# Each head's 64 dimensions laid out contiguously in an attention block: wider moves of q and k, high parts first, and another order of tasks

## The chip, the core and the metric

The kernel runs on one core of a Trainium2 chip. The metric is the device time of one launch in microseconds (us). The kernel before takes 1213.8 us, the median of 3 runs (1212.59 to 1217.93).

## The reference

The input is x, 2048 tokens of 128 numbers. It goes through half a mixture-of-experts layer, an attention layer and half an experts layer again, with a layer norm ahead of each and a residual around each:

```
x = x + 0.5 * ffn(layernorm(x), controller, f1, bias, f2)
x = x + attn(layernorm(x), wq, w_kv_down, w_k_up, w_v_up, wo)
x = x + 0.5 * ffn(layernorm(x), controller, f1, bias, f2)
```

The attention is where the change lies. It has 16 heads of 64 dimensions, keys and values come from a latent of 64 numbers, q and k are rotated (rope), and the mask is causal:

```
def _rotate_half(x):
    d = x.shape[-1] // 2
    return jnp.concatenate([-x[..., d:], x[..., :d]], axis=-1)
q = jnp.einsum('bsd,qd->bsq', x, wq).reshape(B, S, H, D).transpose(0, 2, 1, 3)
kv_latent = jnp.einsum('bsd,ld->bsl', x, w_kv_down)
k = jnp.einsum('bsl,ql->bsq', kv_latent, w_k_up).reshape(B, S, H, D).transpose(0, 2, 1, 3)
v = jnp.einsum('bsl,ql->bsq', kv_latent, w_v_up).reshape(B, S, H, D).transpose(0, 2, 1, 3)
q = q * cos + _rotate_half(q) * sin
k = k * cos + _rotate_half(k) * sin
scores = jnp.einsum('bhsd,bhtd->bhst', q, k) / jnp.sqrt(jnp.float32(D))
scores = scores + causal[None, None]
probs = jax.nn.softmax(scores.astype(jnp.float32), axis=-1).astype(q.dtype)
out = jnp.einsum('bhst,bhtd->bhsd', probs, v)
```

The result goes through wo. All numbers are float32.

## The kernel before, in words

**Engines and order.** Every engine runs a list of instructions written out by hand, and semaphores order the lists. SyncE (SP) issues all transfers. The attention, which takes most of the time, walks over eight pairs of heads (`pair_steps`); pairs 1 to 6 are a hardware loop, pairs 0 and 7 are written out. A pair has four units, one for each block of 512 queries; unit b has 4b + 4 steps, one for each 128 keys that its queries may see, 40 steps in all.

**A step.** TensorE computes the transposed scores of both heads (`scores`, L852 with q and k, L854 with the rows that subtract each query's maximum, L858 the causal mask on a diagonal block). ScalarE takes the exps (`exps`, L1116), GpSimd adds them up (L556), and in each odd step TensorE multiplies two earlier steps' exps with the latents (`pv`, L835). The scores of step i+1 wait for the exps of step i, head by head.

**Tasks between steps.** All the rest of a pair hangs on the steps by a table, `PLAN`: for each unit and step, two lists of tasks, one ahead of the step's pv and one behind it. Each engine does its part of a task at that place of its own list:
- `proj blk kind`: TensorE projects q (kind 0) or k (kind 1) of a block for both heads (L769, three products of 512 columns, since numbers are carried as a high and a low part). ScalarE writes beside it the turned copy that the rotation needs (L1090).
- `split blk kind`: VectorE rotates (L1325, L1327, L1330), writes the high part (L1334) and the low part (L1336) into `parts`, and frees the PSUM banks with the last.
- SP then moves the parts into `q_sides` and `k_sides`, from which the matmuls read (`move_split`, L446).
- `max blk tt c`: a product of q and k (L779, mask L782) whose row maxima VectorE takes (L1343); `colmax` gathers them, `shift` turns them on TensorE (L791) and writes them negated into `q_sides` (L1098).
- `rowsum` (L818) sums the exps over partitions and VectorE inverts them (L1355); `outproj` projects the output of the block before (L805) and VectorE adds it to x (L1368).

Projections, maxima and out projections share two duos of PSUM banks in turn (`own_duo`): each waits until VectorE has freed the duo two uses back. Tasks of blocks 0 to 2 for the next pair stand in units 2 and 3 (`for_next`), those of block 3 in unit 1.

**The gate of a move.** SP moves block 3 of this pair and then blocks 0, 1 and 2 of the next one. A block may not be overwritten before unit 3 has read its keys, so q's move waits until the scores of step 4 blk + 3 of unit 3 are done (`scores_ready`), and each kind waits until its low part is written (`duo_free`). A max of the block waits for all its moves (`qk_ready`).

**Layout.** The 128 partitions hold the two heads' dimensions in quarters: first half of head 0, first half of head 1, second half of head 0, second half of head 1. So the turned copy swaps the two halves of 64 partitions, while each move takes 32 partitions to the place where the matmul wants a head's 64 dimensions together.

Of the kernel before, what the change touches and what calls it, by code (L numbers as in the profile page):

```python
# [60 lines left out]

# [3 lines left out]

# [4 lines left out]

# [114 lines left out]
def outproj_of(blk):  # L185
    return next(at for at, t in in_order(blk + 1) if t[0] == "outproj")
# [66 lines left out]
def macaron_kernel(nc, x_in, wq, w_kv_down, w_k_up, w_v_up, wo, controller, f1, bias, f2,  # L253
                   rope_cos, rope_sin, tie, out):
    persistent, ffn_memory, attn_memory = ExitStack(), ExitStack(), ExitStack()
    with persistent:
# [123 lines left out]
        QK_DMAS = 16  # L380
        WQK_DMAS = 8
# [7 lines left out]
        def _(sp):  # L389
# [6 lines left out]
            for to in range(4):  # L396
                h, part = to % 2, to // 2
                rows, of = slice(32 * to, 32 * to + 32), slice(64 * h + 32 * part, 64 * h + 32 * part + 32)
                sp.dma_start(wq_nat[rows, :, :], wq.rearrange("(a p) d -> p a d", p=P)[of, :, :]
                             ).then_inc(attn_w_loaded, 16)  # L400
                sp.dma_start(wk_nat[rows, :, :], w_k_up.rearrange("(a p) l -> p a l", p=P)[of, :, :]
                             ).then_inc(attn_w_loaded, 16)
# [14 lines left out]
            for b in range(NC):  # L417
                cols = slice(512 * b, 512 * b + 512)
                sp.dma_start(cos_sb[:, cols], rope_cos[:, cols]).then_inc(rope_loaded[b], 16)
                for to in range(4):  # L420
                    of = 32 * (2 * (to % 2) + to // 2)
                    sp.dma_start(sin_sb[32 * to:32 * to + 32, cols], rope_sin[of:of + 32, cols]
                                 ).then_inc(rope_loaded[b], 16)

            def move_split(blk, pair):

                cols = slice(512 * blk, 512 * blk + 512)
                for kind in range(2):
                    at, p = proj_of(blk, kind, pair)
                    sp.wait_ge(duo_free[duo_turn(at, p)], same_duo_before(at, p) + 1)  # L430
                    if kind == 0:

                        wait(sp, scores_ready, 2 * (STEPS * pair - 16 + 4 * (blk + 1)))
                    for h in range(2):
                        other = 64 - 64 * h
                        for part in range(2):
                            of = slice(64 * part + 32 * h, 64 * part + 32 * h + 32)
                            to = slice(64 * h + 32 * part, 64 * h + 32 * part + 32)
                            across = slice(other + 32 * part, other + 32 * part + 32)
# [1019 lines left out]
```

## Time and profile before

| what | time or share |
|---|---|
| median of 3 runs | 1213.8 us |
| the profiled execution, its own time | 1222.77 us |
| its span, first to last instruction | 1220.8 us |
| TensorE busy | 1086.3 us, 89% |
| VectorE busy | 777.6 us, 64% |
| GpSimd busy | 639.9 us, 52% |
| ScalarE busy | 538.6 us, 44% |
| mean granted TensorE clock | 0.942 of full |

The profiled execution took 9.0 us longer than the median. Shares are means over stages with different limits, so the stretches of one pair say more than this table. Times within a trace are in us from the start of the span. A matmul's end is modelled, and matmuls overlap, so that the start of the next one says more than the duration. Behind an instruction, in brackets, stands how long its engine was idle before it and what ended that.

### The profile page before, as it was taken

How to read it: one execution, taken by the hardware profiler on the slowest of the kernel's cores; microseconds unless marked ns; L12 is line 12 of the kernel's file. 1: busy time of each engine (PE TensorE's matmuls, PEld its weight loads, DVE VectorE, ACT ScalarE, POOL GpSimd, SP SyncE). 2: the span in 40 equal slices, each digit the busy share in tenths (PEclk: the TensorE clock that was granted, in tenths of full speed). 3: DMA queues.
4: the chain of work that ended last, by engine and by line, in shares of the span. 5: the costliest groups of instructions: out<-in, count | busy, mean ns of one | idle time of the engine just before them, and what ended most of it. 6: DMA issues, size and time to landing. Idle time of an engine off the chain costs nothing.

```text
span 1220.8 us, 18986 instructions
## 1 busy us (share of the span) xinstructions
PE 1086.3 (89%) x6334; PEld 668.1 (55%) x6334; DVE 777.6 (64%) x1251; ACT 538.6 (44%) x1026; POOL 639.9 (52%) x339
## 2 busy tenths in 40 slices
PE   4786699899989999899989998999899989998857
PEld 3575455556555655466536654665466555555436
DVE  8568576556755676567555756476647664774575
ACT  3643244443354435343444454344434444335644
POOL 3312146564566456645664566455754666465720
PEclk9795599998998999999999999999989999998999
DMA  7023320242024101411041204220422033200211
GB/s 228 2 70 75 81 52 1 56 100 52 1 53 99 39 18 31 110 30 35 12 111 32 52 0 103 51 52 0 100 55 52 0 80 75 52 1 1 94 46 35
DMA packets 44522, 65.21 MB, mean 53 GB/s; under 512 B 11104, under 2 KB 16448, under 8 KB 44224
## 3 DMA queue, kind: packets, MB, share of 16 engines
q1 hardware_dynamic: 44480, 64.65, 21.9%
q8 instruction: 26, 0.43, 0.1%
q14 instruction: 16, 0.13, 0.0%
HBM read 13.24 MB, written 1.05 MB: 12 GB/s over the span
## 4 chain that ended last, share of the span: by engine, by line
PE 68%; DVE 12%; SPq 8%; ACT 5%; issue 4%; DMA 3%; POOL 1%; ACTq 0%; DVEq 0%; POOLq 0%
PE psum L835 17%; PE psum L779 11%; PE psum L852 10%; PE psum L854 8%; SPq L446 8%; PE psum L818 5%; DVE row_max L1343 4%; PE psum L769 3%; PE psum L805 3%; PE psum L708 2%; DMA k_sides<-parts 2%; PE psum L858 1%; PE psum L782 1%; ACT probs L1116 1%; PE psum L791 1%
## 5 line engine op out<-in xcount | busy, mean ns | idle before, releaser
L556 POOL TENSOR_TENSOR rowacc<-probs,rowacc 128x1024 f32<-128x1024 f32 (+3 forms) x264 | 521.4, 1975 | 253.8 <-ACT probs L1116 245.1
L1116 ACT ACTIVATE probs<-psum 128x512 f32<-128x512 f32 (+3 forms) x640 | 314.8, 530 | 484.4 <-PE psum L854 309.6
L1343 DVE TENSOR_REDUCE row_max<-psum 128x2 f32<-128x1024 f32 (+3 forms) x320 | 330.5, 1062 | 200.8 <-PE psum L782 103.0
L835 PE MATMUL psum<-probs,latent 128*64 128x512 f32 (+3 forms) x1280 | 278.8, 557 | 0.0
L852 PE MATMUL psum<-q_sides,k_sides 128*128 128x512 f32 (+3 forms) x640 | 264.9, 414 | 14.1 <-ACT probs L1116 12.9
L779 PE MATMUL psum<-k_sides,q_sides 128*128 128x512 f32 (+3 forms) x640 | 221.5, 428 | 54.6 <-DMA k_sides<-parts 33.0
L854 PE MATMUL psum<-q_sides,k_sides 128*128 128x512 f32 (+3 forms) x640 | 237.2, 371 | 0.0
L779 PEld LDWEIGHTS psum<-k_sides,q_sides 128*128 128x128 f32 x640 | 115.9, 201 | 124.7 <-issue 71.4
L852 PEld LDWEIGHTS psum<-q_sides,k_sides 128*128 128x128 f32 x640 | 124.1, 194 | 106.2 <-issue 46.4
L835 PEld LDWEIGHTS psum<-probs,latent 128*64 128x64 f32 x1280 | 79.9, 140 | 124.5 <-issue 99.9
L854 PEld LDWEIGHTS psum<-q_sides,k_sides 128*128 128x128 f32 x640 | 123.4, 193 | 13.5 <-issue 0.7
L556 POOL TENSOR_TENSOR rowacc<-probs 128x1024 f32<-128x1024 f32 x24 | 57.2, 2384 | 130.9 <-ACT probs L1116 130.9
L1325 DVE TENSOR_TENSOR rope_a<-psum,cos_sb 128x512 f32<-128x512 f32 x64 | 45.2, 706 | 89.9 <-ACT psum L1090 88.9
L1090 ACT COPY psum<-psum 64x512 f32<-64x512 f32 x128 | 71.4, 558 | 52.5 <-PE psum L769 49.8
L1368 DVE SCALAR_TENSOR_TENSOR x_sb<-psum,rinv,x_sb 128x128 f32<-128x128 f32 x256 | 71.9, 344 | 10.9 <-PE psum L805 9.8
L818 PEld LDWEIGHTS psum<-ones_col,rowacc 128*128 128x128 f32 x512 | 61.8, 194 | 3.8 <-ACT q_sides L1098 2.1
L818 PE MATMUL psum<-ones_col,rowacc 128*128 128x1 f32 x512 | 60.8, 248 | 1.5 <-ACT q_sides L1098 1.3
L782 PE MATMUL psum<-causal_bf,ident_bf 128*128 128x128 bf16 x256 | 60.2, 240 | 0.0
L858 PE MATMUL psum<-causalT_bf,ident_bf 128*128 128x128 bf16 x256 | 59.8, 234 | 0.0
L1330 DVE TENSOR_TENSOR psum<-psum,rope_a 128x512 f32<-128x512 f32 x64 | 44.8, 700 | 7.0 <-DVE psum L1327 0.5
L556 POOL TENSOR_TENSOR rowacc<-probs,zero_col 128x1024 f32<-128x1024 f32 x8 | 15.1, 1892 | 60.9 <-ACT probs L1116 60.9
L1334 DVE CAST parts<-psum 128x512 fp32r<-128x512 f32 x64 | 44.3, 692 | 3.4
(110 smaller groups left out, 1001.6 us busy)
## 6 DMA issues: line engine op xcount, KB each, us to landing
q_sides<-parts SPq DMA_DIRECT2D x128, 128.0 KB, 2.4
k_sides<-parts SPq DMA_DIRECT2D x128, 128.0 KB, 2.4
q_sides<-parts SPq DMA_DIRECT2D x128, 64.0 KB, 2.0
k_sides<-parts SPq DMA_DIRECT2D x128, 64.0 KB, 2.0
f_sb<-in_L_ffn_f_dram SPq DMA_DIRECT2D x2, 2048.0 KB, 8.9
x_sb<-in_L_attn_x_dram SPq DMA_DIRECT2D x4, 256.0 KB, 3.7
cos_sb<-in_rope_cos_dram SPq DMA_DIRECT2D x4, 256.0 KB, 3.1
sin_sb<-in_rope_sin_dram SPq DMA_DIRECT2D x16, 64.0 KB, 2.8
```

The source lines that it names most:

```text
L446: sp.dma_start(at_.bitcast(F32), of_.bitcast(F32)).then_inc(qk_ready[blk], 16)
L556: nc.gpsimd.tensor_tensor(acc, slot[:, :, q0:512], before, ALU.add).then_inc(acc_done, 1)
L779: last = nc.tensor.matmul(psum[:, bank + 1 - h, 0:n], q_split[:, h, q0:q0 + P], k_twice[:, h, 512 * c:512 * c + n], start=True, stop=c < blk)
L782: last = nc.tensor.matmul(psum[:, bank + 1 - h, n - P:n], ident_bf[:, :], causal_bf[:, :], start=False, stop=True)
L818: last = nc.tensor.matmul(psum[:, 7, TPC * h + tt:TPC * h + tt + 1], rowacc[:, b % 2, h, P * tt:P * tt + P], ones_col[:, :], start=True, s ...
L835: last = nc.tensor.matmul(psum[64 * h:64 * h + 64, 6, q0:512], latent[:, i, :], probs[:, (UNIT_START[b] + i) % 4, h, q0:512], start=i == 0 ...
L852: nc.tensor.matmul(psum[:, h, q0:512], k_twice[:, h, keys], q_split[:, h, cols], start=True, stop=False)
L854: done = nc.tensor.matmul(psum[:, h, q0:512], k_ones[:, h, keys], q_shift[:, h, cols], start=False, stop=i < 4 * b)
L858: done = nc.tensor.matmul(psum[:, h, q0:q0 + P], ident_bf[:, :], causalT_bf[:, :], start=False, stop=True)
L1116: nc.scalar.activation(probs[:, (UNIT_START[b] + i) % 4, h, q0:512], psum[:, h, q0:512], ACT.Exp, scale=DH ** -0.5).then_inc(exp_done, 1)
L1343: nc.vector.reduce_max(row_max[:, :, tt, blk % 2, c:c + 1], psum[:, 2 + 2 * turn:4 + 2 * turn, 0:n], AX_X).then_inc(duo_free[turn], 1)
L1368: added = nc.vector.scalar_tensor_tensor(out=tok, in0=psum[:, 2 + 2 * turn + h, P * tt:P * tt + P], scalar=rinv[:, TPC * h + tt:TPC * h + ...
```

## The change

The two heads' dimensions now lie contiguously in the partitions: head 0 in 0 to 63, head 1 in 64 to 127. The weights and the sines are therefore loaded whole (2 loads in place of 8 for wq and w_k_up, 1 in place of 4 for each block of sines). The rotation's partner now lies 32 partitions away, so ScalarE's turned copy takes four copies of 32 partitions. A move takes the 64 partitions of a head, four moves a kind in place of eight. The two that need only the high part wait for it alone (`hi_ready`), and are issued ahead of the two that need the low part. VectorE's reciprocal waits for its own sums of the block before. The table `PLAN` is another one; two lines of it stand below.

```diff
-    [("", ""), ("split 0 0", "proj 1 0, split 0 1"), ("rowsum", "split 1 0"), ("outproj", "proj 1 1"), ("", ""),
+    [("", "proj 0 1"), ("", "proj 1 0"), ("split 0 0, split 0 1", "rowsum, split 1 0, outproj"), ("proj 1 1", ""),
...
-        QK_DMAS = 16
-        WQK_DMAS = 8
+        QK_DMAS = 8
+        WQK_DMAS = 2
...
-                for to in range(4):
-                    of = 32 * (2 * (to % 2) + to // 2)
-                    sp.dma_start(sin_sb[32 * to:32 * to + 32, cols], rope_sin[of:of + 32, cols]
-                                 ).then_inc(rope_loaded[b], 16)
+                sp.dma_start(sin_sb[:, cols], rope_sin[:, cols]).then_inc(rope_loaded[b], 16)
...
                 for kind in range(2):
                     at, p = proj_of(blk, kind, pair)
+                    sp.wait_ge(hi_ready, 8 * pair + 2 * blk + kind + 1)
+                    if kind == 0:
+
+                        wait(sp, scores_ready, 2 * (STEPS * pair - 16 + 4 * (blk + 1)))
+                    rows = [slice(64 * h, 64 * h + 64) for h in range(2)]
+                    for h in range(2):
+                        h_part = hi[rows[h], blk % 2, kind, :]
+                        to, of = ((q_sides[rows[h], :, h, cols], h_part.unsqueeze(1).broadcast_to([64, 2, 512]))
+                                  if kind == 0 else (k_twice[rows[1 - h], h, cols], h_part))
+                        sp.dma_start(to.bitcast(F32), of.bitcast(F32)).then_inc(qk_ready[blk], 16)
                     sp.wait_ge(duo_free[duo_turn(at, p)], same_duo_before(at, p) + 1)
-                    if kind == 0:
-
-                        wait(sp, scores_ready, 2 * (STEPS * pair - 16 + 4 * (blk + 1)))
                     for h in range(2):
-                        other = 64 - 64 * h
-                        for part in range(2):
-                            of = slice(64 * part + 32 * h, 64 * part + 32 * h + 32)
-                            to = slice(64 * h + 32 * part, 64 * h + 32 * part + 32)
-                            across = slice(other + 32 * part, other + 32 * part + 32)
-                            h_part, l_part = hi[of, blk % 2, kind, :], lo[of, blk % 2, kind, :]
-                            places = ([(q_sides[to, :, h, cols], h_part.unsqueeze(1).broadcast_to([32, 2, 512])),
-                                       (q_split[across, h, cols], l_part)] if kind == 0 else
-                                      [(k_sides[to, :, h, cols], parts[of, blk % 2, kind, :, :]),
-                                       (k_twice[across, h, cols], h_part)])
-                            for at_, of_ in places:
-                                sp.dma_start(at_.bitcast(F32), of_.bitcast(F32)).then_inc(qk_ready[blk], 16)
+                        to, of = ((q_split[rows[1 - h], h, cols], lo[rows[h], blk % 2, kind, :]) if kind == 0 else
+                                  (k_sides[rows[h], :, h, cols], parts[rows[h], blk % 2, kind, :, :]))
+                        sp.dma_start(to.bitcast(F32), of.bitcast(F32)).then_inc(qk_ready[blk], 16)
...
-                    for part in range(2):
-                        to, of = slice(64 * part, 64 * part + 64), slice(64 - 64 * part, 128 - 64 * part)
-                        nc.scalar.copy(psum[to, bank + 1, :], psum[of, bank, :]).then_inc(turned_ready, 1)
+                    for to in range(0, P, 32):
+                        of = to + 32 if to % 64 == 0 else to - 32
+                        nc.scalar.copy(psum[to:to + 32, bank + 1, :], psum[of:of + 32, bank, :]).then_inc(turned_ready, 1)
...
                     dve.wait_ge(rowsum_mm, before + 1)
+                    if not (isinstance(p, int) and p == 0 and b == 1):
+                        last, in_pair = (outproj_of(b - 2), p) if b > 0 else (outproj_of(2), p - 1)
+                        dve.wait_ge(duo_free[duo_turn(last, in_pair)], same_duo_before(last, in_pair) + 1)
                     nc.vector.reciprocal(rinv[:, :], psum[:, 7, 0:8]).then_inc(rinv_ready, 1)
```

TensorE before, loop, unit 3, from the pv products of step 1 to the fourth projection in step 3 (L835 pv, L769 projection, L852 and L854 scores, L818 row sum, L805 out projection; L224 and the register rows are bookkeeping):

```order
L835 MATMUL psum<-probs,latent 64x128 x2
...
L769 MATMUL psum<-xT_lo,w_hi 128x512
L224 ISA
...
L854 MATMUL psum<-q_sides,k_sides 128x512
L812 REGISTER_ALU
L818 MATMUL psum<-ones_col,rowacc 128x1 x8
...
L805 MATMUL psum<-w_out,o_sb 128x128 x8
L835 MATMUL psum<-probs,latent 64x512 x4
L224 REGISTER_ALU
L769 MATMUL psum<-xT_hi,w_hi 128x512
```

The same place in the changed kernel (L826 pv, L760 projection, L843 and L845 scores, L809 row sum, L796 out projection):

```order
L826 MATMUL psum<-probs,latent 64x128 x2
...
L760 MATMUL psum<-xT_lo,w_hi 128x512
L225 ISA
...
L809 MATMUL psum<-ones_col,rowacc 128x1 x8
L796 MATMUL psum<-w_out,o_sb 128x128 x8
L225 ISA
...
L845 MATMUL psum<-q_sides,k_sides 128x512
L225 REGISTER_ALU
L760 MATMUL psum<-xT_hi,w_hi 128x512
L760 MATMUL psum<-xT_hi,w_lo 128x512
L760 MATMUL psum<-xT_lo,w_hi 128x512
L826 MATMUL psum<-probs,latent 64x512 x4
```

The out projection stood behind the scores of step 3 and now stands straight behind the row sum in step 2, ahead of those scores; the fourth projection stood behind the long pv products of step 3 and now stands ahead of them. The second projection of block 0, which was in step 10 of unit 2, is in step 0 of this unit, ahead of this piece.

SP before, loop, the first five of the eight moves of one kind of one block (L446):

```order
L446 DMA q_sides<-parts 32x2x512
L446 DMA q_sides<-parts 32x512
L446 DMA q_sides<-parts 32x2x512
L446 DMA q_sides<-parts 32x512
L446 DMA q_sides<-parts 32x2x512
```

The changed kernel, both kinds of one block (L432 the two moves of high parts, L437 the two with low parts):

```order
L432 DMA q_sides<-parts 64x2x512 x2
L433 ISA
L437 DMA q_sides<-parts 64x512 x2
L423 REGISTER_ALU
L432 DMA k_sides<-parts 64x512 x2
L437 DMA k_sides<-parts 64x2x512 x2
```

Before, eight moves of a kind alternate between two sizes, 64 KB and 128 KB; now there are two of 256 KB and two of 128 KB a kind, grouped by what they wait for.

## Rows read from the trace of the kernel before

**Rows 1.** Units 3, 0, 2, 1: us, busy PE PEld DVE ACT POOL, clock, DMA share, GB/s

```profile
725.10:776.50 51.40, 45.60 (x226) 24.82 (x225) 28.66 (x45) 22.57 (x43) 32.59 (x16) 0.97 0.40 92
776.50:790.30 13.80, 13.59 (x89) 9.46 (x88) 7.87 (x15) 5.01 (x11) 5.71 (x4) 0.88 0.00 0
688.60:725.10 36.50, 35.21 (x186) 20.86 (x184) 24.79 (x37) 16.26 (x32) 22.50 (x11) 1.00 0.00 0
790.30:814.70 24.40, 23.63 (x137) 14.62 (x135) 18.27 (x27) 11.56 (x24) 13.33 (x7) 1.00 0.28 65
```

**Rows 2.** Waits of TensorE in one pair: total us, times, longest

```profile
PE psum L779 <- DMA k_sides<-parts: 4.5, 2, 2.5
PE psum L779 <- DVE row_max L1343: 1.6, 4, 0.5
PE psum L852 <- ACT probs L1116: 1.3, 3, 0.8
```

**Rows 3.** Timeline of TensorE, unit 3: start us, us, instruction

```profile
732.75 0.40 PE L854 MATMUL psum<-q_sides,k_sides 128*128 128x512 f32 x1
...
738.79 0.50 PE L852 MATMUL psum<-q_sides,k_sides 128*128 128x512 f32 x1 [0.82 <-ACT probs L1116]
...
745.03 0.33 PE L779 MATMUL psum<-k_sides,q_sides 128*128 128x128 f32 x1 [2.00 <-DMA k_sides<-parts]
...
760.01 0.73 PE L779 MATMUL psum<-k_sides,q_sides 128*128 128x512 f32 x2 [2.54 <-DMA k_sides<-parts]
```

**Rows 4.** Timeline of SP's queue, moves of blocks 0 and 1

```profile
733.17 5.18 SPq L446 DMA_DIRECT2D q_sides<-parts  x8
738.40 5.18 SPq L446 DMA_DIRECT2D k_sides<-parts  x8
747.91 5.18 SPq L446 DMA_DIRECT2D q_sides<-parts  x8
```

**Rows 5.** Busy time by stretch: behind a gate, behind a wait, end of unit 0

```profile
738.40:743.50 5.10, 4.24 (x16) 1.75 (x16) 3.23 (x5) 2.84 (x6) 4.05 (x2) 1.00 0.66 153
761.70:764.80 3.10, 3.10 (x9) 0.70 (x8) 0.31 (x1) 0.64 (x2) 2.30 (x1) 0.50 0.43 97
785.50:789.70 4.20, 4.20 (x25) 2.39 (x24) 3.32 (x9) 0.00 (x0) 0.69 (x1) 0.61 0.00 0
```

**Rows 6.** Timeline of SP's queue, the load of the cosines

```profile
78.89 0.42 SPq L419 DMA_DIRECT2D cos_sb<-in_rope_cos_dram  x1
```

**Rows 7.** DMA issues: count, KB each, median us to landing

```profile
k_sides<-parts SPq DMA_DIRECT2D x128, 128.0 KB, 2.4
q_sides<-parts SPq DMA_DIRECT2D x128, 64.0 KB, 2.0
...
cos_sb<-in_rope_cos_dram SPq DMA_DIRECT2D x4, 256.0 KB, 3.1
```

**Rows 8.** Timeline of ScalarE, start of unit 3

```profile
725.92 1.08 ACT L1116 ACTIVATE probs<-psum 128x512 f32<-128x512 f32 x2 [1.37 <-PE psum L854]
...
728.65 0.59 ACT L1104 COPY o_sb<-psum 128x512 f32<-128x512 f32 x1 [0.21 <-PE psum L835]
729.53 1.14 ACT L1090 COPY psum<-psum 64x512 f32<-64x512 f32 x2 [0.30 <-PE psum L769]
```

**Rows 9.** Timeline of TensorE, unit 3: pv, row sum, out projection

```profile
727.73 0.87 PE L835 MATMUL psum<-probs,latent 128*64 128x256 f32 x8
...
730.25 1.84 PE L818 MATMUL psum<-ones_col,rowacc 128*128 128x1 f32 x16
...
733.07 1.16 PE L805 MATMUL psum<-w_out,o_sb 64*128 64x128 f32 x16
...
739.97 1.94 PE L835 MATMUL psum<-probs,latent 128*64 128x512 f32 x8
```

**Rows 10.** Timeline of VectorE: first and last of a split's five instructions

```profile
732.47 0.69 DVE L1325 TENSOR_TENSOR rope_a<-psum,cos_sb 128x512 f32<-128x512 f32 x1
...
735.33 0.69 DVE L1336 TENSOR_TENSOR parts<-psum,parts 128x512 fp32r<-128x512 f32 x1
```

More of the change, by code:

```diff
@@ L394, in _ @@
             sp.dma_start(bias_nat[:, :], bias.rearrange("e s f -> e (s f)")).then_inc(consts_loaded, 16)
-            for to in range(4):
[L397 to L402, printed above, removed]
+            sp.dma_start(wq_nat[:, :, :], wq.rearrange("(a p) d -> p a d", p=P)).then_inc(attn_w_loaded, 16)
+            sp.dma_start(wk_nat[:, :, :], w_k_up.rearrange("(a p) l -> p a l", p=P)).then_inc(attn_w_loaded, 16)
             sp.dma_start(wv_nat[:, :, :], w_v_up.rearrange("(a p) l -> p a l", p=P)).then_inc(attn_w_loaded, 16)
@@ L419, in _ @@
                 sp.dma_start(cos_sb[:, cols], rope_cos[:, cols]).then_inc(rope_loaded[b], 16)
-                for to in range(4):
-                    of = 32 * (2 * (to % 2) + to // 2)
-                    sp.dma_start(sin_sb[32 * to:32 * to + 32, cols], rope_sin[of:of + 32, cols]
-                                 ).then_inc(rope_loaded[b], 16)
+                sp.dma_start(sin_sb[:, cols], rope_sin[:, cols]).then_inc(rope_loaded[b], 16)
             def move_split(blk, pair):
@@ L429, in move_split @@
                     at, p = proj_of(blk, kind, pair)
-                    sp.wait_ge(duo_free[duo_turn(at, p)], same_duo_before(at, p) + 1)
+                    sp.wait_ge(hi_ready, 8 * pair + 2 * blk + kind + 1)
                     if kind == 0:
                         wait(sp, scores_ready, 2 * (STEPS * pair - 16 + 4 * (blk + 1)))
+                    rows = [slice(64 * h, 64 * h + 64) for h in range(2)]
                     for h in range(2):
-                        other = 64 - 64 * h
-                        for part in range(2):
-                            of = slice(64 * part + 32 * h, 64 * part + 32 * h + 32)
-                            to = slice(64 * h + 32 * part, 64 * h + 32 * part + 32)
-                            across = slice(other + 32 * part, other + 32 * part + 32)
-                            h_part, l_part = hi[of, blk % 2, kind, :], lo[of, blk % 2, kind, :]
-                            places = ([(q_sides[to, :, h, cols], h_part.unsqueeze(1).broadcast_to([32, 2, 512])),
-                                       (q_split[across, h, cols], l_part)] if kind == 0 else
-                                      [(k_sides[to, :, h, cols], parts[of, blk % 2, kind, :, :]),
-                                       (k_twice[across, h, cols], h_part)])
-                            for at_, of_ in places:
-                                sp.dma_start(at_.bitcast(F32), of_.bitcast(F32)).then_inc(qk_ready[blk], 16)
+                        h_part = hi[rows[h], blk % 2, kind, :]
+                        to, of = ((q_sides[rows[h], :, h, cols], h_part.unsqueeze(1).broadcast_to([64, 2, 512]))
+                                  if kind == 0 else (k_twice[rows[1 - h], h, cols], h_part))
+                        sp.dma_start(to.bitcast(F32), of.bitcast(F32)).then_inc(qk_ready[blk], 16)
+                    sp.wait_ge(duo_free[duo_turn(at, p)], same_duo_before(at, p) + 1)
+                    for h in range(2):
+                        to, of = ((q_split[rows[1 - h], h, cols], lo[rows[h], blk % 2, kind, :]) if kind == 0 else
+                                  (k_sides[rows[h], :, h, cols], parts[rows[h], blk % 2, kind, :, :]))
+                        sp.dma_start(to.bitcast(F32), of.bitcast(F32)).then_inc(qk_ready[blk], 16)
             def pair_moves(p, last):
@@ L1322, in task @@
                     if isinstance(p, int) and p <= 0:
-                        dve.wait_ge(rope_loaded[blk], 80)
-                    dve.wait_ge(turned_ready, 2 * (n + 1))
+                        dve.wait_ge(rope_loaded[blk], 32)
+                    dve.wait_ge(turned_ready, 4 * (n + 1))
                     nc.vector.tensor_tensor(rope_a[:, kind, :], straight, cos_sb[:, cols], ALU.mult
```

25 rows, old and new, of the table PLAN are left out of this document.

## The prediction

> **What bounds the kernel now.** I read the engines by stretch first. The attention runs eight head pairs, and a pair of the middle loop takes 126.1 us. In one pair (units 3, 0, 2 and 1 of it, cut at the first scores of each), TensorE is idle for 51.4 - 45.6 = 5.8 us of unit 3, 0.2 of unit 0, 1.3 of unit 2 and 0.8 of unit 1, about 8 us in all [rows 1]. So TensorE bounds the pair, and what can be won is its idle time and the time that it spends at half clock. The waits of TensorE in a pair say on whom: the moves of k (4.5 us, twice a pair) and VectorE's maxima (1.6 us); exps come third [rows 2]. The timeline of TensorE shows where: in unit 3, 2.00 us ahead of the first max of block 0 and 2.54 us ahead of the first max of block 1 [rows 3]. The queue's rows show why. A block's moves may start only when unit 3 has read the old block, which for block 0 is the end of the scores of step 3 (732.75 + 0.40 = 733.15). The queue starts at 733.17, issues eight moves of q in 5.18 us and eight of k in 5.18 us, and the max starts at 745.03, 11.9 us after the gate [rows 3, 4]. The issue is the bound there: the DMA engines are busy for 0.66 of the time while it runs, at 153 GB/s [rows 5]. After the second wait TensorE runs at 0.50 of its clock for 3.1 us (level 1.2 GHz), and at the end of unit 0, after no long wait, at 0.61 for 4.2 us: 1.55 and 1.6 us lost a pair [rows 5].
>
> **Moves.** One move takes 5.18 / 8 = 0.65 us to issue [rows 4]. A load of 128 rows was issued in 0.42 us [rows 6], so rows don't make an issue longer, and four moves in place of eight take 2.6 us. The gated blocks 0 and 1 have both kinds ready, so eight issues take 5.2 us after the gate in place of 10.4. A move of 64 KB lands after 2.0 us and one of 128 KB after 2.4 [rows 7]: 0.4 us for 64 KB. The largest becomes 256 KB, and no row shows such a move inside the chip: 2.4 if width costs nothing, 3.2 by that slope, 3.1 for a load of 256 KB from HBM [rows 7]; I take 3.2. The block then lands 5.2 + 3.2 = 8.4 us after its gate. The bounds: 5.2 + 2.4 = 7.6 if nothing queues, and 1.57 MB at 153 GB/s + 2.0 = 12.3 if the transfers go no faster than now [rows 5, 7].
>
> When does TensorE arrive? For block 0 it took 743.03 - 733.15 = 9.9 us from gate to wait [rows 3]. Of this the new order takes out the out projection (1.16, now ahead of the gate) and a wait of 0.82 on exps, and puts in 1.7 and 0.3 us (below): 9.9 us again. For block 1 it took from 747.9 to 757.5 (760.01 - 2.54), 9.6 us [rows 3, 4], and the work in between is the same but for one max of nearly the same size. Both arrive over 1 us after the moves have landed. **So 2.0 + 2.5 = 4.5 us of waiting go, and with the second the 1.55 us at half clock.** Sending the high parts ahead helps little here, as both parts are long written when the gate opens.
>
> **Copies.** Each projection is turned by four copies of 32 rows in place of two of 64. Two took 1.14 us [rows 8], and the copy of 128 rows beside them 0.59, so rows don't count and each costs 0.57: 2.28 us a projection. ScalarE has room by share (22.6 us busy of unit 3's 51.4 [rows 1]), so the 8 x 1.14 = 9.1 us a pair cost nothing where TensorE has 3.0 us of work (2.28, 0.15 to start, 0.6 for half of the exps) between a projection's end and the scores that need the next step's exps. An odd step brings two pv products of 1.94 us [rows 9] and 1.1 us of scores (741.91 to 743.03 [rows 3, 9]), which is just that. Three places have less:
> - unit 1, step 0: step 1 has lost its row sum, and holds 1.1 us of scores and 0.8 of short pv products (0.87 for a like pair [rows 9]): TensorE waits 1.1 us;
> - unit 3, steps 0 to 3. The second projection of block 0 now stands in step 0. ScalarE ends the exps of step 0 at 1.9 us from the unit's start (727.0 less 725.1), then four copies to 4.2, exps to 5.3, the copy of the output (0.59) to 5.9, four copies to 8.2 [rows 1, 8]. VectorE's split takes 735.33 + 0.69 - 732.47 = 3.55 us [rows 10], so q of block 1 is free of its bank at 11.8. TensorE has scores 2 at 4.8 (0.2 us late), the row sum (1.84) to 7.7, waits 0.2 for the other split, out projection 1.16 [rows 9] and scores 3 to 10.2. Its next projection wants the bank freed at 11.8: **a new wait of 1.7 us**, where 0 stood before;
> - after that projection the scores of step 5 wait about 0.3.
>
> The old waits on exps, 1.3 us in three [rows 2], 0.82 of it behind the fourth projection [rows 3], become 0.2 + 0.3: -0.8, with the 0.2 for the other split -0.6.
>
> **Maxima.** One max moves from unit 2 to unit 0, one to unit 1. In unit 2 VectorE has 14 in place of 15, spread wider, and of its 1.3 us of idle time I leave 0.4: -0.9. In unit 1 the maxima of block 2 come behind the second split, and the step 6 pair waits for their reduces, 0.75 us; the old 0.8 of idle time there goes: about 0. With the 1.1 from the copies, units 1 and 2 together are +0.2. The added wait ahead of the reciprocal is for VectorE's own sums one block earlier; what is queued behind it (split, sums) is there in any case: 0, bound 0.1.
>
> **Sum.** Unit 3: -4.5 - 1.55 - 0.6 + 1.7 = -4.95, about -4.9, in the seven pairs that prepare a next one: -34. Units 1 and 2: +0.2 x 8 = +2. The opening has 1 us more of copies on its path and no longer 5.2 us of issue for each kind in a row; bounds -2 and +1, I take 0. The fewer loads at the start are issued while the first matmuls wait for layer norms, not for weights: 0. In all -32 us. The profiled execution took 1222.8 (its span 1220.8), so 1191; the median of the runs, 1213.8, is 9.0 lower: **1182 us**. Below 0.5% (1207.7 to 1219.9 is "within") a measurement of this kernel can't tell a difference from none.
>
> **Rivals.**
> A. *The copies become the bound.* Every projection costs TensorE its 1.14 us, as ScalarE takes the next exps only after the copies: +9.1 a pair, less the 6.0 won by the moves and the clock, +3.1 x 7 = +22: 1236. It decides from the point where TensorE's own work behind a projection is under 3.0 us. For it: the 0.82 us wait stands right behind a projection with one step of scores behind it [rows 3]. Against it: five of eight places have a long pv in between.
> B. *The moves transfer no faster.* Twice the size at 153 GB/s lands at 12.3 us: waits of 2.4 and 2.7 us stay, with the 1.55 of half clock, and against -4.9 that is +1.8 x 7: +13, with units 1 and 2 +15, 1229. For it: no row has a 64-row move. Against it: the engines are only 0.66 busy while issue is the bound [rows 5]. The Trainium skill (SBUF — State Buffer, section on Door 1, the DMA port swizzle) says that 64 rows reach no more ports than 32, so that a wider move gains no bandwidth; by it this rival is the outcome if two moves in flight don't lie on both halves. The moves of the two heads lie on different halves, and no run here shows a move alone.
> C. *Half clock comes back in unit 3.* Row sum, out projection and a wait of 1.7 us now stand close together. The end of unit 0, row sum and out projection among short scores, runs at 0.61 today [rows 5]; a stretch like it costs +1.6 x 7 = +11: 1193. Against it: a wait of 2.00 us ahead of block 0's max is followed by no loss. [...]
> D. *More goes.* With the row sum next to long pv in unit 0, its half clock goes too (-1.6 x 8 = -13): 1169.
> E. *An exchange.* The wait for the bank in unit 3 grows to the 4.5 that goes (each split 1 us later than I have it, through ScalarE's queue), and the clock falls there: 1213, no change.
>
> **Chances.** Forecast 0.47, C 0.16, D 0.10, A 0.07, B 0.07, E 0.13. The forecast's own range is 1170 to 1200 (landing 7.6 to 10, waits 0.7 off either way). Faster by over 0.5% (forecast, C, D and the lower part of E): 0.75; within: 0.12; slower (A, B): 0.13. The range 1164 to 1215 leaves out A, B and the edges.
>
> **What would show it.** Right: no wait for a DMA above 0.5 us ahead of block 0's and block 1's first max; eight issues within 5.5 us of each gate and landing near 8.4; copies of 0.57 us, four a projection; a wait of 1.5 to 2 us of the fourth projection in unit 3 on VectorE's split; pair length near 121.3 us. Wrong: waits on moves that stay (B), waits of scores on exps above 3 us a pair (A), a granted clock under 0.95 in unit 3 (C).

## The result and the profile after

The changed kernel takes 1160.97 us, the median of four runs (1157.78 to 1163.44), against 1213.19 (1212.24 to 1217.93): a ratio of 0.956 (95% interval 0.953 to 0.960; such intervals stand in brackets below). The forecast was 1182 with a range of 1164 to 1215, so the direction was right and the gain, 52 us, was larger than the 32 forecast and than the range allowed.

Busy time and clock of TensorE by stretch come first: the page's columns are the stretch, its length, busy time (and instructions) of PE, PEld, DVE, ACT and POOL, granted clock, share of the DMA engines and GB/s. Units 3, 0, 1 and 2 of one pair of the changed kernel, then all six pairs of the loop, from the first issue of block 0's q to the same issue six pairs on, and then a stretch of unit 3 and one behind a gate:

```profile
567.33:614.39 47.06, 45.65 (x230) 25.83 (x228) 29.22 (x46) 29.33 (x55) 33.23 (x17) 0.96 0.42 100
614.39:628.92 14.53, 14.32 (x92) 9.30 (x91) 7.59 (x10) 5.01 (x11) 5.74 (x4) 0.88 0.00 0
628.92:654.04 25.12, 23.69 (x140) 14.51 (x139) 18.02 (x29) 14.00 (x28) 13.35 (x7) 1.00 0.26 63
654.04:687.47 33.43, 33.26 (x180) 20.04 (x178) 23.98 (x38) 16.10 (x32) 22.04 (x10) 1.00 0.00 0
217.96:937.38 719.42, 698.57 (x3792) 418.03 (x3792) 473.84 (x728) 386.36 (x757) 446.88 (x223) 0.97 0.22 53
575.40:578.90 3.50, 3.45 (x20) 2.31 (x20) 3.23 (x5) 1.74 (x5) 2.19 (x1) 0.57 0.00 0
580.00:585.00 5.00, 4.78 (x21) 1.96 (x21) 3.57 (x9) 4.17 (x8) 3.06 (x2) 1.00 0.97 232
```

The same six pairs of the kernel before:

```profile
225.33:985.41 760.08, 710.43 (x3794) 423.00 (x3794) 477.49 (x727) 332.38 (x661) 444.69 (x223) 0.97 0.22 50
```

A pair takes 719.42 / 6 = 119.9 us in place of 126.7. TensorE is idle for (719.42 - 698.57) / 6 = 3.5 us of it in place of 8.3, and busy for 2.0 us less, 0.9 of which is less time lost at half clock (23.9 us in the six pairs before, 18.6 after, by the granted clock of the two traces). Against [rows 1], unit 3 is 4.3 us shorter although it has taken over a projection, unit 2 is 3.1 shorter (it gave up that projection and a max), and unit 1 is 0.7 longer (it has a wait). Unit 0, which took a max, is 0.7 longer in this pair only: in the loop's five other pairs it runs at full clock and takes 12.9 us, 0.9 less than in [rows 1]. One of them:

```profile
376.19:389.08 12.89, 12.68 (x93) 8.87 (x92) 7.60 (x10) 5.01 (x11) 5.74 (x4) 1.00 0.00 0
```

What TensorE waited for, total us, times and longest, over the six pairs of the kernel before (the last row is the row sum's):

```profile
PE psum L779 <- DMA k_sides<-parts: 28.4, 12, 3.1
PE psum L779 <- DVE row_max L1343: 9.4, 24, 0.5
PE psum L852 <- ACT probs L1116: 7.7, 18, 0.8
PE psum L779 <- DVE parts L1336: 1.6, 6, 0.3
PE psum L818 <- ACT q_sides L1098: 1.3, 6, 0.2
```

and of the changed kernel (L770 max, L843 scores, L760 projection, L796 out projection):

```profile
PE psum L843 <- ACT probs L1107: 12.5, 24, 1.3
PE psum L760 <- DVE parts L1327: 3.3, 5, 1.4
PE psum L770 <- DVE row_max L1334: 2.2, 12, 0.2
PE psum L796 <- DVE parts L1327: 1.0, 6, 0.2
PE psum L770 <- DMA k_sides<-parts: 0.9, 3, 0.5
```

The reader sees the two waits on moves [rows 2] gone, the waits on row maxima down to a quarter, and those on exps and banks up by 4.8 and 2.7 us. The queue of one pair shows eight issues in 5.57 us after the gate (start, length; two issues a row), answering [rows 4]:

```profile
578.88 1.24 SPq L432 DMA_DIRECT2D q_sides<-parts  x2
580.24 1.61 SPq L437 DMA_DIRECT2D q_sides<-parts  x2
581.96 1.17 SPq L432 DMA_DIRECT2D k_sides<-parts  x2
583.17 1.28 SPq L437 DMA_DIRECT2D k_sides<-parts  x2
```

and the page's last section, KB each and median us from issue to landing, answers [rows 7]:

```profile
q_sides<-parts SPq DMA_DIRECT2D x64, 256.0 KB, 3.6
k_sides<-parts SPq DMA_DIRECT2D x64, 256.0 KB, 3.7
q_sides<-parts SPq DMA_DIRECT2D x64, 128.0 KB, 3.6
k_sides<-parts SPq DMA_DIRECT2D x64, 128.0 KB, 2.9
```

**How runs are compared below.** Each run has a span and a mean granted clock. Span x clock is the time that would be left if TensorE never ran at its lower level (an estimate, but a steady one: it counts half clock in full, even where a wait would have filled the time), and the rest is "lost at half clock". In 47 runs of the kernel before, taken with the experiments, which took 1208 to 1226 us, the first spread over 1142 to 1153 and the second over 57 to 81. Three more runs of it, of 1230 to 1238 us, count as slow and are left out here and below. So most of the scatter between runs of one kernel is the clock's. The profile that the prediction was read from had 1150 and 71. Medians, in us (the kernel before is that of E0; beside the other experiments it had 1149 to 1150 and 62 to 68):

| kernel | time | at full clock | lost |
|---|---|---|---|
| before (run again) | 1215 | 1148 | 66 |
| changed | 1161 | 1106 | 53 |
| old table | 1232 | 1158 | 73 |
| new table, old layout | 1188 | 1124 | 62 |
| before, four copies | 1237 | 1170 | 65 |
| new table, four copies, 16 moves | 1221 | 1135 | 84 |
| changed, moves of 32 | 1218 | 1135 | 81 |
| before, new rows for units 0 to 2 | 1191 | 1130 | 59 |
| changed, old row for unit 3 | 1193 | 1135 | 57 |
| changed, waits for low | 1164 | 1107 | 55 |
| changed, fourth projection later | 1187 | 1116 | 69 |
| changed, row sum earlier | 1161 | 1107 | 53 |
| changed, row sum and a max | 1168 | 1106 | 61 |

The change is -42 us at full clock and -13 lost; the forecast had -32, 1.55 x 7 = 11 of it by the clock, so -21 at full clock. The missing 20 us are waits or work at full clock.

### The profile page after: what moved, and what is told of

It reads as the page before. It is cut to its first block, busy times and chain, and to the rows that moved or that the text cites. A ratio compares the mean times of both kernels' runs of the same rounds, so it can differ in the third digit from the quotient of the medians.

```text
span 1161.4 us, 18914 instructions
## 1 busy us (share of the span) xinstructions
PE 1064.1 (92%) x6334; PEld 657.0 (57%) x6334; DVE 770.9 (66%) x1251; ACT 610.5 (53%) x1154; POOL 641.7 (55%) x339
## 4 chain that ended last, share of the span: by engine, by line
PE 73%; DVE 10%; ACT 9%; issue 4%; DMA 1%; SPq 1%; POOL 1%; ACTq 0%; DVEq 0%; POOLq 0%
PE psum L826 18%; PE psum L770 14%; PE psum L843 11%; PE psum L845 9%; ACT psum L1081 4%; PE psum L809 4%; PE psum L760 3%; PE psum L796 3%; PE psum L699 2%; ACT probs L1107 2%; DVE row_max L1334 2%; PE psum L773 2%; PE psum L849 1%; PE psum L782 1%; DVE xn L1181 1%
## 5 line engine op out<-in xcount | busy, mean ns | idle before, releaser
L843 PE MATMUL psum<-q_sides,k_sides 128*128 128x512 f32 (+3 forms) x640 | 267.5, 418 | 19.7 <-ACT probs L1107 18.1
L826 PE MATMUL psum<-probs,latent 128*64 128x512 f32 (+3 forms) x1280 | 277.0, 555 | 0.0
L845 PE MATMUL psum<-q_sides,k_sides 128*128 128x512 f32 (+3 forms) x640 | 236.8, 370 | 0.0
L770 PE MATMUL psum<-k_sides,q_sides 128*128 128x512 f32 (+3 forms) x640 | 210.1, 416 | 13.8 <-DVE parts L1327 7.1
L843 PEld LDWEIGHTS psum<-q_sides,k_sides 128*128 128x128 f32 x640 | 124.0, 194 | 100.6 <-ACT probs L1107 65.0
L770 PEld LDWEIGHTS psum<-k_sides,q_sides 128*128 128x128 f32 x640 | 115.7, 197 | 93.3 <-issue 78.0
L1081 ACT COPY psum<-psum 32x512 f32<-32x512 f32 x256 | 141.4, 552 | 34.7 <-PE psum L760 28.0
L826 PEld LDWEIGHTS psum<-probs,latent 128*64 128x64 f32 x1280 | 79.5, 139 | 127.5 <-issue 99.6
L845 PEld LDWEIGHTS psum<-q_sides,k_sides 128*128 128x128 f32 x640 | 123.1, 192 | 10.7 <-issue 0.7
L809 PEld LDWEIGHTS psum<-ones_col,rowacc 128*128 128x128 f32 x512 | 61.9, 193 | 2.1
L809 PE MATMUL psum<-ones_col,rowacc 128*128 128x1 f32 x512 | 59.7, 246 | 0.0
L547 POOL TENSOR_TENSOR rowacc<-probs,zero_col 128x1024 f32<-128x1024 f32 x8 | 15.2, 1894 | 61.4 <-ACT probs L1107 61.4
L1089 ACT ACTIVATE q_sides<-psum 1x512 fp32r<-1x512 f32 x64 | 37.6, 588 | 18.6 <-PE psum L782 17.2
```

What stands on the lines that cost most here:

```text
L547: nc.gpsimd.tensor_tensor(acc, slot[:, :, q0:512], before, ALU.add).then_inc(acc_done, 1)
L770: last = nc.tensor.matmul(psum[:, bank + 1 - h, 0:n], q_split[:, h, q0:q0 + P], k_twice[:, h, 512 * c:512 * c + n], start=True, stop=c < blk)
L809: last = nc.tensor.matmul(psum[:, 7, TPC * h + tt:TPC * h + tt + 1], rowacc[:, b % 2, h, P * tt:P * tt + P], ones_col[:, :], start=True, s ...
L826: last = nc.tensor.matmul(psum[64 * h:64 * h + 64, 6, q0:512], latent[:, i, :], probs[:, (UNIT_START[b] + i) % 4, h, q0:512], start=i == 0 ...
L843: nc.tensor.matmul(psum[:, h, q0:512], k_twice[:, h, keys], q_split[:, h, cols], start=True, stop=False)
L845: done = nc.tensor.matmul(psum[:, h, q0:512], k_ones[:, h, keys], q_shift[:, h, cols], start=False, stop=i < 4 * b)
```

## The experiments

**The kernel before, run again.** No edit.

> The kernel before, unchanged, for the granted clock of each of its runs. The two profiles differ by 17 us in the time lost at half clock, 5 us of it in the first 66 us, where the change moves nothing on TensorE. If that is chance from run to run, this kernel's runs spread over some 5 to 10 us in lost time, and this profile's first 66 us lose 3.4 us or less; if the loads of the weights in pieces cause it, they lose 8.5 us again.

1215.2 us, ratio 1.000 [0.996, 1.004]. The same ten microseconds near the start, in the profile before and in this one:

```profile
41.00:51.00 10.00, 10.00 (x109) 6.37 (x111) 2.16 (x3) 3.93 (x6) 0.14 (x1) 0.51 0.00 0
```

```profile
41.00:51.00 10.00, 8.93 (x285) 6.80 (x285) 5.05 (x5) 5.32 (x8) 4.35 (x3) 1.00 0.02 5
```

The same instructions run at 0.51 of the clock in one run and at 1.00 in the other, so the 5 us at the start are chance and not the loads: against this profile the changed kernel reaches the loop's first gate 0.5 us earlier (217.96, here 218.47). The forecast's 0 for the start and the opening stands.

**The parts on their own.** In E1 the changed kernel has the old `PLAN`, in E2 the kernel before has the new one (with the reciprocal's wait). E3 is the kernel before with

```diff
-                    for part in range(2):
-                        to, of = slice(64 * part, 64 * part + 64), slice(64 - 64 * part, 128 - 64 * part)
-                        nc.scalar.copy(psum[to, bank + 1, :], psum[of, bank, :]).then_inc(turned_ready, 1)
+                    for to in range(0, P, 32):
+                        of = (to + 64) % 128
+                        nc.scalar.copy(psum[to:to + 32, bank + 1, :], psum[of:of + 32, bank, :]).then_inc(turned_ready, 1)
```

> The changed kernel (new layout, 8 moves a block, high parts ahead, four copies) with the task table of before. It tells what the moves give without the table. Theory M (the moves carry the gain): the two waits on the moves of k, 4.5 us a pair, go as they did in the changed kernel (0.2 us left), the copies lengthen the wait of 0.82 us behind the fourth projection by about 1.1, and the stretch at half clock behind block 1's first max (1.55) goes: -4.5 x 7 + 1.1 x 7 = -24, with the clock -35, so 1178 to 1190 us. Theory T (the table carries it, since the moves' waits turn into other waits without it): over 1200 us, with new waits of 3 us or more a pair on exps or on the split.

> The kernel before (old layout, 16 moves a block, two copies) with the new task table and the reciprocal's wait. Theory M: unit 2 gives 1.7 us a pair as in the changed kernel, but TensorE now comes to block 0's first max 8.7 us after the gate and the sixteen moves land 11.9 us after it: waits on the moves of k of about 3.2 and 2.5 us stay, 5.7 in place of 4.5. -1.7 + 1.2 - 0.3 = -0.8 a pair: 1200 to 1212 us. Theory T: 1175 to 1190 us with waits on the moves under 2 us a pair.

> The kernel before, its turned copy made by four copies of 32 partitions in place of two of 64; nothing else. It prices the copies. By the prediction (each copy 0.57 us, hidden where TensorE has 3 us of work behind a projection): 0.82 becomes about 1.9 behind the fourth projection of unit 3, but the wait on the moves two steps later takes most of it back, as it is set by the gate; +0 to +0.8 a pair, 1213 to 1220 us. By rival A (copies bound): 1.14 us for each of 8 projections, less at most 2.3 absorbed by the waits on moves: +5 to +9 a pair, 1250 us or more.

E1 1232.4 us, ratio 1.016 [1.010, 1.022]; E2 1187.6, 0.980 [0.976, 0.984]; E3 1237.1, 1.021 [1.015, 1.026]. Neither theory held whole. E1 came out slower, as theory T said, with 3.1 us a pair more of waits for the splits' banks; E2's time lies in T's range too, but its waits on moves stayed at 28.5 / 6 = 4.75 us a pair, where T had under 2. Layout and moves alone make the kernel slower, the table alone gives half, and both together give 52. Waits of TensorE over six pairs of E1 (exps, the fourth projection's bank, row maxima, bank):

```profile
PE psum L842 <- ACT probs L1106: 21.3, 36, 2.1
PE psum L759 <- DVE parts L1326: 13.3, 12, 1.2
PE psum L769 <- DVE row_max L1333: 9.3, 24, 0.5
PE psum L769 <- DVE parts L1326: 6.8, 6, 1.1
```

E3 has these four rows to the same tenth, and 8.7 us of waits on moves besides. So under the old table the moves' waits do go in E1, as theory M said, and the copies take more than that back: exps +13.6 and banks +18.5 in six pairs. Rival A's mechanism is real there: E3's +23 lies between what the prediction's price for the copies gave (0 to +6) and what rival A gave (+37 or more), both a miss.

**Copies and moves under the new table.** E10 is E2 with the four copies of E3. E4 is the changed kernel with

```diff
-        QK_DMAS = 8
+        QK_DMAS = 16
...
+                    def rows(h, part):
+                        return slice(64 * h + 32 * part, 64 * h + 32 * part + 32)
```

and each of its moves issued once for each part.

> The kernel before with the new task table and its turned copy made by four copies; old layout, 16 moves. Against the same kernel with two copies (1187.6) it prices the copies under the new table; under the old one they cost 23 us. If the table's places are what makes four copies affordable: waits of scores on exps about 2 us a pair in place of 0.3, 1.3 of it in unit 1, the rest taken by the waits on moves: +9 to +12, 1197 to 1200 us, and no wait of a projection for its bank above 2 us. If the table does nothing for the copies: +20 us or more, 1208 to 1220 us.

> The changed kernel with each move cut into two of 32 partitions, 16 a block, everything else kept (layout, table, copies, high parts ahead). Theory M (the issue of a move, 0.65 us, sets when a block lands): sixteen issues take 10.4 us again, the block lands about 12 us after its gate and TensorE comes after 8.7: waits of about 3.2 and 2.5 us on the moves of k come back, with half clock behind them +40 to +50 in all: 1200 to 1212 us. Rival: the issue is not the bound, since the parts are spread over the queue's engines and the table gives time: under 1175 us, waits on moves under 2 us a pair.

E10 1221.3 us, ratio 1.002 [0.999, 1.005]; E4 1218.0, 1.001 [0.999, 1.004], above the 1200 to 1212 of theory M. The waits of E10 over six pairs:

```profile
PE psum L780 <- DMA k_sides<-parts: 30.1, 18, 3.5
PE psum L853 <- ACT probs L1117: 12.6, 24, 1.3
PE psum L770 <- DVE parts L1337: 1.9, 4, 0.6
```

E2 to E10: the waits on exps are what was expected (12.6 / 6 = 2.1 a pair, 1.3 the longest) and so is the full-clock time, 1124 to 1135; but 22 us more are lost at half clock. That made the expected 1197 to 1200 a miss and put the time just past the other branch (1208 to 1220), whose waits did not come. So four copies cost 11 us at full clock under the new table and 22 under the old (E3), but 34 and 23 in time. E10 and E4 are alike, so neither the layout by itself nor the order of the high parts matters; from either to the changed kernel, eight moves in place of sixteen are worth 29 us at full clock, against the 4.5 x 7 = 31.5 of the forecast, and 28 to 31 us less lost. Issue was the bound, as the prediction had it: sixteen issues of 32 partitions bring the waits back (29.5 us in six pairs of E4, 4.9 a pair).

**Unit 3 apart from the others.** E11 is the kernel before with the new rows of `PLAN` for units 0 to 2 (and the reciprocal's wait), E12 the changed kernel with the old row for unit 3. In both the second projection of block 0 stays at the end of unit 2, so its place counts as part of unit 3's order. E12's edit:

```diff
-     ("max 3 2 0", ""), ("max 3 1 0", "max 3 1 3"), ("outproj, proj 0 0", ""), ("colmax 3", ""), ("", "shift 3"),
+     ("max 3 2 0", ""), ("max 3 1 0", "max 3 1 3"), ("outproj, proj 0 0", ""), ("colmax 3", ""), ("", "shift 3, proj 0 1"),
...
-    [("", "proj 0 1"), ("", "proj 1 0"), ("split 0 0, split 0 1", "rowsum, split 1 0, outproj"), ("proj 1 1", ""),
+    [("", ""), ("split 0 0", "proj 1 0, split 0 1"), ("rowsum", "split 1 0"), ("outproj", "proj 1 1"), ("", ""),
```

> The kernel before (old layout, 16 moves, two copies) with the new table's rows for units 0, 1 and 2 and the old row for unit 3; the projection that the new table has at the start of unit 3 stands at the end of unit 2, as before had it. It separates the maxima's order from unit 3's. Theory S (the maxima spread wider over units 0 to 2 are what the prediction under-sized): waits on row maxima fall from 1.6 to about 0.4 us a pair and TensorE's maxima take 1.4 us less in all, -2.6 x 8 = -21, 1190 to 1198 us, with the waits on the moves of k at 4.5 us a pair as before. Rival U (the gain of the new table, 26 us with the old layout, comes from unit 3's order): 1208 to 1216 us.

> The changed kernel with the old row for unit 3 (and that projection at the end of unit 2). It tells which part of the new table makes four copies affordable. Theory U3 (unit 3: the old row turns q and k within two steps, so each projection waits for a bank that the longer copies hold): waits of projections for the split's bank of about 2 us a pair and exps over 3 us a pair, +5 x 7, 1190 to 1211 us. Rival (units 0 to 2: the projections of block 3): 1160 to 1175 us, with such waits below 1 us a pair.

E11 1191.2 us, ratio 0.978 [0.971, 0.986]: theory S. E12 1193.4, 0.982 [0.975, 0.988], within U3's range: the waits on exps are 5.2 us a pair (over 3 expected), those of projections for the bank 1.1 (about 2 expected). The waits of E11 over its six pairs, then of E12:

```profile
PE psum L780 <- DMA k_sides<-parts: 26.9, 14, 2.9
PE psum L853 <- ACT probs L1117: 7.7, 18, 0.8
PE psum L780 <- DVE row_max L1344: 1.9, 10, 0.2
```

```profile
PE psum L843 <- ACT probs L1107: 31.2, 36, 2.1
PE psum L760 <- DVE parts L1327: 6.4, 6, 1.1
PE psum L770 <- DVE row_max L1334: 2.2, 12, 0.2
```

E11 leaves the waits on moves and exps where they were and takes those on row maxima from 9.4 to 1.9: 24 us, 18 of them at full clock. With these rows in all four, the rest reads as a square: old unit 3 with the old layout 1191.2 (E11), new unit 3 with the old layout 1187.6 (E2), old unit 3 with the new layout 1193.4 (E12), both new 1161.0. Unit 3's order and the new layout (with its copies and moves) are worth nothing that can be told apart and 30 us together: the order gives the copies their cover, the moves take the wait that the order alone leaves.

**The details.** In E5 the queue waits for the low part ahead of all four moves of a kind. E7 sets the fourth projection of unit 3 two steps later:

```diff
-"rowsum, split 1 0, outproj"), ("proj 1 1", ""),
-     ("", "split 1 1"), ("", ""),
+"rowsum, split 1 0, outproj"), ("", ""),
+     ("", ""), ("proj 1 1", "split 1 1"),
```

E8 sets the row sum of unit 1 back into step 1 (`("rowsum", "")`, and `("max 2 2 2", "")` in step 4), and E14 moves `max 2 3 2` from step 3 to step 4 besides.

> The changed kernel with the queue waiting for the low part of each kind before it issues any of its four moves, as before did. By the prediction (both parts are long written when the gate of blocks 0 and 1 opens): no wait on a move above 0.6 us, 1158 to 1164 us. Rival: block 2's and block 3's moves, whose split ends after the gate, land later and a max waits: 1166 us or more.

> The changed kernel with the fourth projection of unit 3 (proj 1 1) ahead of the pv of step 5 in place of step 3, its split behind that pv. The bank it waits for is then free (at 11.8 us from the unit's start, the projection comes at about 15). Theory X (the half clock ahead of it comes from what stands before it, row sum and out projection, and only hides the bank's wait): the wait of 0 to 1.4 us goes, the half clock stays; 0.4 x 7 = -3 us, 1156 to 1161 us. Theory Y (the half clock comes of the gaps around it): both go, 1.7 to 2.2 us a pair, -12 to -15 us, 1146 to 1150 us. Third: the split now ends later than block 1's gate and its moves wait, or exps wait behind the projection: 1161 to 1175 us.

> The changed kernel with the row sum of unit 1 back in step 1, behind the third block's first projection, as before had it. By the prediction's term (the copies of that projection cost 1.1 us there because the row sum has gone, measured 1.27): that wait goes, -1.3 x 8 = -10 us, 1148 to 1153 us. Rival: the wait only moves, to the maxima of step 4 and 5, which lose the row sum's cover of VectorE: within 3 us of the changed kernel, 1158 to 1164 us.

> The changed kernel with the row sum of unit 1 back in step 1 and the max that then waited 1.2 us for the second split's bank moved from step 3 to step 4. With the row sum alone moved the copies' wait fell from 1.3 to 0.4 us and 7.3 us of bank waits came in six pairs. If only the place of that max was wrong: -1.2 x 8 more, 1148 to 1154 us. Rival: VectorE then has one max more in step 4 and 5 and TensorE waits for row maxima there: 1157 to 1164 us.

E5: 1163.8 us, ratio 0.959 [0.951, 0.967]; the longest wait on a move is 0.7 us (0.6 expected) and its full-clock time is 1107, so the order of the high parts is worth nothing that can be told. E7: 1187.1, 0.973 [0.966, 0.980], slower than all three branches allowed. Its fourth projection no longer waits, but block 0's maxima come next, and one of them needs the bank that the later split holds:

```profile
PE psum L770 <- DVE parts L1327: 10.7, 6, 2.2
```

That is 1.8 us a pair, 10 us at full clock; 16 more are lost at half clock. Where they are lost speaks against Y: in all six pairs half clock still stands just ahead of the gate, though the projection and its wait are gone from there. But X isn't shown either: E2, which has the changed kernel's order and two copies, runs there at full clock in five of six pairs. One pair of E7, then the same place in E2:

```profile
590.70:593.70 3.00, 3.00 (x16) 2.00 (x12) 2.83 (x5) 1.31 (x3) 2.13 (x1) 0.50 0.00 0
```

```profile
585.20:588.20 3.00, 3.00 (x28) 2.42 (x27) 2.27 (x5) 0.80 (x2) 2.73 (x2) 1.00 0.00 0
```

E8: 1161.0, 0.953 [0.946, 0.959]; the exps' wait falls from 12.5 to 5.0 us in six pairs and 7.3 us of waits of a max for the second split's bank take its place (the rival, at another wait than it named). E14: 1168.2, 0.961 [0.954, 0.968], above both of its ranges and no gain at full clock: waits on exps are 7.5 us in six pairs, and the max still waits 5.0 for its bank. No variant is better than the changed kernel.

## Why the prediction missed

Step by step, as it was worked out:

- **Moves: right in the wait, a little off in the size.** Eight issues took 5.57 us (5.2 forecast), 0.58 to 0.81 us each. A 256 KB move landed after 3.6 us, not 3.2. The extra is not width alone: moves of 128 KB now take 2.9 to 3.6, where they took 2.4 [rows 7], and the DMA engines are nearly full meanwhile, 0.97 busy at 232 GB/s (above), where they had been 0.66 busy at 153 [rows 5]. The first max of block 0 starts 8.87 us after the gate, 0.18 of it waiting; the forecast had 8.4 for the landing. The 4.5 us a pair went, worth 29 us at full clock against 31.5 (E10).
- **Rival B fell.** The moves of a block go half as fast again, 232 GB/s in place of 153. Per busy time of the DMA engines the rate hardly changed (153 / 0.66 = 232, now 232 / 0.97 = 239 GB/s): what fell away are the engines' gaps between issues, as the prediction had argued. The Trainium skill (SBUF — State Buffer, section on Door 1) says that 64 partitions reach no more ports than 32; the trace agrees in so far as the rate per busy time is the same for both widths. No run here shows a move alone, so what the two heads' different halves do stays open.
- **Copies: right for the new table, at full clock.** Four take 2.28 us, ahead of the exps:

```profile
569.26 2.28 ACT L1081 COPY psum<-psum 32x512 f32<-32x512 f32 x4
571.57 1.09 ACT L1107 ACTIVATE probs<-psum 128x512 f32<-128x512 f32 x2
```

  In unit 1 scores wait 1.27 us behind the first projection (1.1 forecast); exps cost 2.1 us a pair in all. But the prediction took the cover as given, and E3 and E12 show that it is unit 3's order that gives it.
- **The wait of the fourth projection: the place was right, what fills it was not.** Forecast: a start at 11.8 us, 1.7 of them waiting. The bank is free when it was expected. In the first pair TensorE waits 1.41 us there. In the loop's third pair it starts at 579.11 - 567.33 = 11.8 us but waits only 0.26, because it had been at 0.57 of its clock for 3.5 us before (575.40 to 578.90, above). The next pair, without a wait at all:

```profile
695.41 2.08 PE L796 MATMUL psum<-w_out,o_sb 64*128 64x128 f32 x16 [0.17 <-DVE parts L1327]
697.42 0.79 PE L843 MATMUL psum<-q_sides,k_sides 128*128 128x512 f32 x1
...
699.22 0.50 PE L760 MATMUL psum<-xT_hi,w_hi 128*128 128x512 f32 x1
```

  Under the same table E2 waits there at full clock:

```profile
590.05 0.50 PE L770 MATMUL psum<-xT_hi,w_hi 128*128 128x512 f32 x1 [1.76 <-DVE parts L1337]
```

  So rival C's half clock came, at its place, in five of the loop's six pairs (in three of them unit 3 is under the prediction's sign of 0.95), and the wait hides much of its price: the two are one term, not two. (No loss behind the wait on block 0's max, which spoke against C, was read from one pair; in two of the six pairs of that profile half clock stands there.) Waits of projection and out projection for the bank are (3.3 + 1.0) / 6 = 0.7 us a pair, where 1.7 + 0.2 were forecast: 1.2 x 7 = 8 us too much. Of the 11 us that the clock was to give, the loop's six pairs gave 5: 23.9 us were lost in them before (10.2 behind the waits on moves, 13.7 around the end of unit 0), and 18.6 after (15.2 ahead of the fourth projection, 1.7 in unit 0, 1.7 in unit 1).
- **Rival D came too, nearly whole:** unit 0 runs at full clock in five of six pairs (12.89 us, above), where its clock fell in all six before. The prediction had C (+11) and D (-13) as different outcomes; both came and about cancelled, so that the clock's whole term was close (-11 forecast, -13 in the table) is luck. What sets unit 0's clock stays open: with the same row for unit 0 it falls in two of six pairs of E11 and in five of E7.
- **Maxima: this step failed most.** The prediction took 0.9 us of unit 2's idle time, 0.9 x 8 = 7 us, and 0 for unit 1 (to which it also gave a max too many: the table has eight there, before and after). E11, which has these rows of the table and nothing else of the change but the reciprocal's wait, measures -24 us, -18 at full clock (-20 against the kernel before as run beside it). What the prediction overlooked is that the 1.6 us of [rows 2] come from queues of maxima in single steps. Up to five stand in a step of the old table; a max takes TensorE some 0.7 us and VectorE 1.06 in the mean, and it can't start until the one two before it has been reduced. In unit 2 of the kernel before, three in a row:

```profile
704.06 0.69 PE L779 MATMUL psum<-k_sides,q_sides 128*128 128x512 f32 x2
705.09 0.73 PE L779 MATMUL psum<-k_sides,q_sides 128*128 128x512 f32 x2 [0.34 <-DVE row_max L1343]
706.31 0.70 PE L779 MATMUL psum<-k_sides,q_sides 128*128 128x512 f32 x2 [0.49 <-DVE row_max L1343]
```

  In E11 the waits on row maxima fall by 7.5 us in six pairs, and those of maxima for a bank (1.6) and of the row sum (1.3) go: 10.4 / 6 x 8 = 14 of the 18 us. The units' lengths show it too. Unit 2 of E11 is 2.6 us shorter than in [rows 1], and its idle time is all but gone:

```profile
796.48:830.38 33.90, 33.86 (x182) 20.57 (x180) 24.27 (x39) 16.05 (x32) 22.19 (x10) 1.00 0.00 0
```

  Unit 0 took 0.7 of that with the max, so 1.9 us a pair were won there, where 0.9 were forecast; unit 1, which has no added copies in E11, won 0.6 at full clock, where 0 was forecast. That the maxima are most of it is read from these waits; the rows move row sums, out projections and block 3's projections as well, and no run parts them. That E11 loses a little less at half clock (59 against 62 to 66) is inside one kernel's spread.
- **The wait in step 6 of unit 1**, 0.75 forecast, is 0.17 (the row maxima at 648.73): part of the same error.
- **Start and opening: 0, right.** The 5 us between the two profiles at the start were the clock's.

The sum again, at full clock: forecast -21; maxima -11 to -13, the bank's wait -8: -40 to -42, where -42 was measured. So the terms that were mis-sized are these two. At half clock 11 us were forecast and 13 measured, but only 5 of them are seen in the loop, and the rest is no more than the scatter between runs. These corrections are read from different runs, and fit to a few us by chance as well as by merit; what the runs show by themselves is the square above and E11.

Also open is why the kernels with four copies and waits on moves under the new table (E4, E10) lose 81 to 84 us at half clock (medians), where the others lose 53 to 73. Their idle time is 8.0 us a pair, that of the kernel before 8.3, so its total doesn't tell. Their traces show where they lose more: 34 and 38 us in unit 3 of six pairs, where the kernel before loses 10, both ahead of the gate, as the changed kernel does, and behind the waits on moves, as the kernel before does. Why both come together no run tested.

## What to carry to other kernels

A table of tasks has to be priced by what it does to each queue that it spreads, not only by the idle time of the unit that loses a task: here the new order of units 0 to 2, mostly maxima moved by a step or two, gave 24 us of 52, where the change is named for its moves. Test parts of a change in a square: two of them were worth nothing apart and 30 us together, because each takes away the wait that the other leaves. Read the clock in every pair of a loop, and not in one: one pair showed unit 0 below full clock, and five did not. And multiply a run's span by its granted clock before comparing kernels: it took the spread of the kernel before from 18 us to 11.

## What the hardware showed beside that

- Half clock is a term of the first order that a change moves without meaning to: medians of 53 to 84 us in these kernels, and 57 to 81 between runs of one. It does not need a long wait: in the kernel before it comes at the end of unit 0 in all six pairs, where TensorE is idle for 0.2 us of 13.8 [rows 1].
- A move of 64 partitions is issued about as fast as one of 32 (0.58 to 0.81 us against 0.65), and eight of them reach 232 GB/s, where sixteen of 32 reach 153, bound by their issue.
- A copy from PSUM to PSUM takes 0.57 us for 32 partitions x 512 as for 64 x 512, so a turn in four pieces costs twice one in two.
